# First performer of a token mixer: one image at a time against two at a time, with 64-row and 128-row matrix products grouped

## The diff under test

Two images form a pair, 32 periods in all, written out instead of looped. The features of a patch are split as 128 + 64 rows for each image: the 128-row part reads a slot of one image, and the 64-row part of both images lies in one tile, rows 0 to 63 and 64 to 127, so that their products come in turn on the two halves of the array. All 64-row products of the pair are issued first, then all 128-row ones. The mean and the mean of squares leave the main product (256 columns stay): four products of 32 output rows for each pair (streams) collect sums of four pairs in one bank, eight small products (select) turn them, and 1/sigma is made for four pairs at once. Later steps take both images in one instruction where they can. Ten slots are loaded ahead, in the large tile whose clearing is replaced by the clearing of its borders after the first performer. The second performer keeps its code and loses only the branches of the first.

```diff
+        def load_pair(sp, p):
+            slot, to = slots[:, p % SLOTS, :, :], slot_in[p % 4]
+            if p >= 4:
+                sp.wait_ge(to, 48 * (p // 4))
+            if p >= SLOTS:
+                sp.wait_ge(k["main"], 4 * (p - SLOTS) + 4)
+            src = a["x"][2 * p:2 * p + 2, :, :].rearrange("n p t -> p n t")
+            sp.dma_start(slot[0:2 * PIX, 0:2, 0:XCOLS], src).then_inc(to, 16)
+            sp.dma_start(slot[2 * PIX:P, 0:2, 0:T1], src[EMB:2 * PIX, :, S1:XCOLS]).then_inc(to, 16)
+            sp.dma_start(slot[:, 2, 0:T1], a["x"][2 * p:2 * p + 2, 0:EMB, S1:XCOLS]).then_inc(to, 16)
...
+                load_pair(sp, p)
+            sp.wait_ge(k["y"], NPAIR)
+            for name, s_ in k.items():
+                per_unit = 2 if name in ("stat", "square_mean", "var", "var_eps", "rstd") else NCH if name in ("main", "z") else 1
+                sp.sem_inc(s_, per_unit * two.k0 - counted_in_one(name))
             sp.wait_ge(k["y"], two.k0 + two.units)
             sp.dma_start(pw, a["pw"]).then_inc(t_in, 16)
             sp.dma_start(pb, a["pb"]).then_inc(t_in, 16)
...
+        def pool_back1(pool, p):
+            pool.wait_ge(k["yn"], p + 1)
+            pool.wait_ge(k["vb"], p + 1)
+            nc.gpsimd.tensor_tensor(y_mem[0:NT1, G * EMB * p:G * EMB * (p + 1)].rearrange("p (g e) -> p g e", g=G),
+                                    yn1[0:NT1, :, :], vb1[p % 2][0:NT1, :, :], ALU.add).then_inc(k["y"], 1)
+        def pool_residual1(pool, p):
+            pool.wait_ge(k["z"], 4 * p + 4)
+            if p >= 2:
+                pool.wait_ge(k["y"], p - 1)
+            pjb = one.pjb[0:NT1, :].unsqueeze(1).broadcast_to([NT1, G, EMB])
+            nc.gpsimd.tensor_tensor(vb1[p % 2][0:NT1, :, :], z1[p % 2][0:NT1, :, NW - EMB:NW], pjb, ALU.add
+                                    ).then_inc(k["vb"], 1)
+        def pool_rstd1(pool, b):
+            pool.wait_ge(k["var_eps"], b + 1)
+            if b >= 2:
+                pool.wait_ge(k["z"], 4 * BATCH * (b - 1))
+            r = rstd1[b % 2]
+            nc.gpsimd.tensor_tensor(r[0:NT1, :, :], var_eps1[0:NT1, :, :],
+                                    half1[0:NT1, :].rearrange("p (c i) -> p c i", c=NCH), ALU.pow
+                                    ).then_inc(k["rstd"], 1)
+            pool.wait_ge(k["rstd"], 2 * b + 1)
+            nc.gpsimd.tensor_tensor(r[0:NT1, 3, :], r[0:NT1, 3, :], real3[0:NT1, :].broadcast_to([NT1, 2 * BATCH]),
+                                    ALU.mult).then_inc(k["rstd"], 1)
+        def pool_one(pool):
+            pool.wait_ge(k["w_set"], 2)
+            for p in range(-AHEAD, NPAIR + 2):
+                if 0 <= p - 2:
+                    pool_back1(pool, p - 2)
+                if 0 <= p < NPAIR:
+                    pool_residual1(pool, p)
+                if (p + 2) % BATCH == 0 and 0 <= (p + 2) // BATCH < NBATCH:
+                    pool_rstd1(pool, (p + 2) // BATCH)
...
-            for tile, value in ((ones_sq, 1.0), (neg_half, -0.5), (ln_m, -0.5 * float(np.log(M))),
-                                (xbuf[0], 0.0), (xbuf[1], 0.0), (mp, 0.0)):
+            nc.gpsimd.memset(slots[:, :, :, T1:XW], 0.0).then_inc(zeroed, 1)
+            for tile, value in ((ones_sq, 1.0), (neg_half, -0.5), (ln_m, -0.5 * float(np.log(M))), (half1, -0.5),
+                                (sums1, 0.0), (mp1, 0.0), (sum_weights, 0.0)):
                 nc.gpsimd.memset(tile[:], value)
...
+            maps = y1_all.rearrange("p n (r c) -> p n r c", c=PAD1)
+            nc.gpsimd.memset(maps[:, :, 0:PAD1:PAD1 - 1, :], 0.0)
+            nc.gpsimd.memset(maps[:, :, 1:PAD1 - 1, 0:PAD1:PAD1 - 1], 0.0).then_inc(zeroed, 1)
+            nc.gpsimd.memset(mp, 0.0).then_inc(x_made["zero"], 1)
             pool_mlp(pool, one)
             pool.wait_ge(m["out"], two.m0)
             nc.gpsimd.memset(y2_all, 0.0).then_inc(zeroed, 1)
-            pool.wait_ge(zeroed, 2)
...
+        def act_xsq1(act, p):
+            act.wait_ge(slot_in[p % 4], 48 * (p // 4) + 48)
+            if p >= 2:
+                act.wait_ge(k["streams"], p - 1)
+            nc.scalar.activation(xsq1[p % 2], slots[0:2 * PIX, p % SLOTS, 0:2, 0:XCOLS], ACT.Square
+                                 ).then_inc(k["xsq"], 1)
+        def act_sums1(act, b):
+            act.wait_ge(k["streams"], BATCH * (b + 1))
+            if b:
+                act.wait_ge(k["select"], b)
+            nc.scalar.activation(sums1[:, 0:XCOLS], psum[:, 5, 0:XCOLS], ACT.Copy).then_inc(k["sums"], 1)
+        def act_squares1(act, p, h):
+            act.wait_ge(k["z"], 4 * p + 2 * h + 2)
+            if p:
+                act.wait_ge(k["xd"], 2 * (p - 1) + h + 1)
+            nc.scalar.activation(kqsq1[0:NT1, G * h:G * h + G, :].rearrange("p (g s) e -> p g (s e)", s=2),
+                                 z1[p % 2][0:NT1, NCH * h:NCH * h + NCH, EMB:3 * EMB], ACT.Square).then_inc(k["kqsq"], 1)
+        def act_exp1(act, p):
+            act.wait_ge(k["arg"], p + 1)
+            if p >= 2:
+                act.wait_ge(k["kvq"], p - 1)
+            for side in range(2):
+                last = nc.scalar.activation(e1[p % 2][0:NT1, side, :, :, :].rearrange("p i c m -> p c i m"),
+                                            arg1[0:NT1, :, side, :].rearrange("p (c i) m -> p c i m", i=2), ACT.Exp,
+                                            bias=ln_m[0:NT1, 0:1])
+            last.then_inc(k["e"], 1)
+        def act_copies1(act, p):
+            act.wait_ge(k["kvq"], p + 1)
+            if p:
+                act.wait_ge(k["mp"], p)
+                act.wait_ge(k["yp"], p)
+            nc.scalar.activation(kv1, psum[0:EMB + 1, 4, 0:2 * M].rearrange("p (i m) -> p i m", m=M).unsqueeze(2)
+                                 .broadcast_to([EMB + 1, 2, NCH, M]), ACT.Copy)
+            nc.scalar.activation(qT1, psum[:, 4, KV1:MP1].rearrange("p (i t) -> p i t", i=2), ACT.Copy
+                                 ).then_inc(k["kvq_copied"], 1)
+        def act_mp1(act, p):
+            act.wait_ge(k["mp"], p + 1)
+            for c in range(NCH):
+                rows = slice(M * c, M * c + M)
+                last = nc.scalar.activation(mp1[rows, :, (EMB + 1) * c:(EMB + 1) * (c + 1)],
+                                            psum[rows, 4, MP1:MP1 + 2 * (EMB + 1)].rearrange("p (i e) -> p i e", i=2),
+                                            ACT.Copy)
+            last.then_inc(k["mp_copied"], 1)
+        def act_one(act):
+            act.wait_ge(k["w_set"], 2)
+            act_xsq1(act, 0)
+            for p in range(-AHEAD, NPAIR + 1):
+                if 0 <= p - 1:
+                    act_exp1(act, p - 1)
+                if 0 <= p < NPAIR:
+                    act_squares1(act, p, 0)
+                if p + AHEAD + 1 < NPAIR:
+                    act_xsq1(act, p + AHEAD + 1)
+                if 0 <= p < NPAIR:
+                    act_squares1(act, p, 1)
+                if 0 <= p - 1:
+                    act_copies1(act, p - 1)
+                    act_mp1(act, p - 1)
+                if p + AHEAD < NPAIR and (p + AHEAD) % BATCH == BATCH - 1:
+                    act_sums1(act, (p + AHEAD) // BATCH)
...
+        def dve_z1(dve, p, h, i):
+            b = p // BATCH
+            if h == 0 and i == 0:
+                if p % BATCH == 0:
+                    dve.wait_ge(k["rstd"], 2 * b + 2)
+                if p >= 2:
+                    dve.wait_ge(k["kvq"], p - 1)
+                    dve.wait_ge(k["vb"], p - 1)
+            dve.wait_ge(k["main"], 4 * p + 2 * h + i + 1)
+            for c in (2 * h, 2 * h + 1):
+                at = NW * (c % 2)
+                last = nc.vector.scalar_tensor_tensor(
+                    out=z1[p % 2][0:NT1, 2 * c + i, 0:NW], in0=psum[0:NT1, 2 * i + h, at:at + NW],
+                    scalar=rstd1[b % 2][0:NT1, c, BATCH * i + p % BATCH:BATCH * i + p % BATCH + 1],
+                    in1=bias_1[0:NT1, c // 3, :], op0=ALU.mult, op1=ALU.add)
+            last.then_inc(k["z"], 1)
+        def dve_xd1(dve, p, h):
+            dve.wait_ge(k["kqsq"], 2 * p + h + 1)
+            if p and h == 0:
+                dve.wait_ge(k["arg"], p)
+            nc.vector.tensor_reduce(xd1[0:NT1, NCH * h:NCH * h + NCH, :].rearrange("p g s -> p (g s)"),
+                                    kqsq1[0:NT1, G * h:G * h + G, :], AX_X, ALU.add).then_inc(k["xd"], 1)
+        def dve_arg1(dve, p):
+            dve.wait_ge(k["xd"], 2 * p + 2)
+            dve.wait_ge(k["z"], 4 * p + 4)
+            if p:
+                dve.wait_ge(k["e"], p)
+            nc.vector.scalar_tensor_tensor(out=arg1[0:NT1, :, :, :],
+                                           in0=xd1[0:NT1, :, :].unsqueeze(3).broadcast_to([NT1, G, 2, M]), scalar=-0.5,
+                                           in1=z1[p % 2][0:NT1, :, 0:2 * M].rearrange("p g (s m) -> p g s m", s=2),
+                                           op0=ALU.mult, op1=ALU.add).then_inc(k["arg"], 1)
+        def dve_back1(dve, p):
```

(202 more changed lines are left out.)

161 lines of the change are left out of this document (71 added, 90 removed).

## The computation

```python
def _prm_exp(x, w):
    xd = jnp.sum(x * x, -1, keepdims=True) * 0.5
    wtx = jnp.einsum('btd,md->btm', x, w)
    return jnp.exp(wtx - xd) / jnp.sqrt(jnp.float32(w.shape[0]))

def _performer(x, ...):
    h = _ln(x, n1g, n1b)
    kqv = h @ kqvw + kqvb
    k, q, v = (kqv[..., :EMB], kqv[..., EMB:2 * EMB], kqv[..., 2 * EMB:])
    kp, qp = (_prm_exp(k, wrand), _prm_exp(q, wrand))
    D = jnp.einsum('btm,bm->bt', qp, jnp.sum(kp, 1))[..., None]
    kptv = jnp.einsum('btd,btm->bdm', v, kp)
    y = jnp.einsum('btm,bdm->btd', qp, kptv) / (D + 1e-08)
    y = v + (y @ projw + projb)
    h2 = _ln(y, n2g, n2b)
    return y + (jax.nn.gelu(h2 @ w1 + b1, approximate=False) @ w2 + b2)

t = _unfold(x, 7, 4, 2)      # 64 x 441 x 147
t = _performer(t, *a1)       # the change is in here
```

## The kernel as it stood

| what | us |
|---|---|
| busy in the span: TensorE / VectorE / ScalarE / GpSimd | 1192.0 / 1017.9 / 710.1 / 525.5 |
| from 300 to 430 us (first performer), the same engines | 128.78 / 96.52 / 70.44 / 56.03 |
| granted TensorE clock there, as a share of full speed | 1.00 |
| the first 1/sigma on GpSimd starts at | 55.63 |
| a copy of kv, of qT, and of one quarter of mp (ScalarE) | 0.273, 0.263, 0.217 |
| den, rec and yn of one image (VectorE) | 0.155, 0.178, 0.424 |
| clearing of the 16,928 columns of late (GpSimd) | 14.21, from 7.01 |

### Its profile

One profiled execution on the slowest core, in us unless ns is written; L12 is line 12 of the kernel. 1 busy time (PEld: TensorE's weight loads), 2 busy tenths in 40 slices (PEclk: granted clock), 3 DMA queues, 4 the chain that ended last, 5 costly groups with the idle time before them and its releaser, 6 DMA issues.

```text
span 1386.2 us, 26414 instructions
## 1 busy us (share of the span) xinstructions
PE 1192.0 (86%) x7248; PEld 895.3 (65%) x7248; DVE 1017.9 (73%) x4615; ACT 710.1 (51%) x1885; POOL 525.5 (38%) x583
## 2 busy tenths in 40 slices
PE   2899999999999699589999963788988889889875
PEld 1666666666666366366666641677877778778864
DVE  4377777777777688488888760588888889888972
ACT  0155555555555488556556353455555555456432
POOL 5144444444444477112222250234343444434431
PEclk9899999999999699799999966799999999999987
DMA  1001010100101000000000010000000000000000
GB/s 50 11 26 31 26 31 26 27 29 26 31 26 31 1 1 0 0 1 0 0 0 0 1 43 28 1 1 7 5 3 6 3 6 3 6 4 6 7 6 6
DMA packets 14910, 17.80 MB, mean 13 GB/s; under 512 B 3951, under 2 KB 14256, under 8 KB 14834
## 3 DMA queue, kind: packets, MB, share of 16 engines
q1 hardware_dynamic: 14834, 17.02, 4.5%
HBM read 15.18 MB, written 1.82 MB: 12 GB/s over the span
## 4 chain that ended last, share of the span: by engine, by line
PE 42%; DVE 27%; issue 18%; ACT 5%; SPq 3%; POOL 3%; DMA 1%; ACTq 1%; POOLq 0%; DVEq 0%
PE psum L1290 13%; DVE late L1159 5%; DVE late L1147 4%; PE psum L1305 4%; PE psum L1334 3%; ACT mp L585 2%; PE psum L1316 2%; DVE tapsum L917 2%; DVE late L1079 2%; PE psum L1483 2%; PE psum L1368 2%; PE psum L1382 2%; PE psum L1513 2%; DVE late L1183 1%; SPq L382 1%
## 5 line engine op out<-in xcount | busy, mean ns | idle before, releaser
L1290 PE MATMUL psum<-a_wcat,xbuf 128*126 128x259 f32 (+2 forms) x1664 | 438.8, 398 | 31.7 <-DVE tapsum L917 30.7
L1290 PEld LDWEIGHTS psum<-a_wcat,xbuf 128*126 128x126 f32 (+2 forms) x1664 | 291.3, 192 | 146.2 <-DVE z L905 47.7
L398 POOL TENSOR_TENSOR rstd<-var_eps,neg_half 126x2 f32<-126x2 f32 (+1 forms) x160 | 113.1, 707 | 439.8 <-DVE var_eps L894 439.8
L905 DVE SCALAR_TENSOR_TENSOR z<-psum,rstd,a_bias 126x257 f32<-126x257 f32 (+1 forms) x320 | 140.4, 481 | 78.1 <-POOL rstd L398 68.9
L490 POOL TENSOR_TENSOR late<-late,kmask 96x648 f32<-96x648 f32 x88 | 116.6, 1336 | 162.1 <-ACT late L739 162.0
L1483 PE MATMUL psum<-late 96*108 96x216 f32 x528 | 106.4, 351 | 0.0
L1483 PEld LDWEIGHTS psum<-late 96*108 96x108 f32 x528 | 92.2, 177 | 5.2
L585 ACT ACTIVATE mp<-psum 32x65 f32<-32x65 f32 x320 | 69.1, 216 | 42.8 <-PE psum L1326 40.0
L567 ACT ACTIVATE e<-arg,ln_m 126x256 f32<-126x256 f32 (+1 forms) x80 | 40.7, 508 | 96.2 <-DVE arg L935 96.2
L1159 DVE MATCH_REPLACE8 late<-late 108x36 f32<-108x36 f32 x528 | 87.8, 180 | 0.0
L1147 DVE MAX8 late<-late 108x8 f32<-108x36 f32 x792 | 84.1, 181 | 2.5 <-issue 1.5
(11 more groups left out here) (172 smaller groups left out, 2644.2 us busy)
## 6 DMA issues: line engine op xcount, KB each, us to landing
xbuf<-in_x SPq DMA_DIRECT2D x64, 173.2 KB, 2.3
out<-late SPq DMA_DIRECT2D x22, 81.0 KB
xbuf<-in_wqkv SPq DMA_DIRECT2D x2, 436.5 KB
y_mem<-in_a_w SPq DMA_DIRECT2D x1, 480.0 KB
y_mem<-in_pw SPq DMA_DIRECT2D x1, 480.0 KB
xbuf<-in_wproj SPq DMA_DIRECT2D x2, 168.0 KB
y_mem<-in_blora SPq DMA_DIRECT2D x1, 288.0 KB
a_w<-in_a_w SPq DMA_DIRECT2D x4, 64.0 KB
```

The costliest lines, as they stand in the source:

```text
L398: nc.gpsimd.tensor_tensor(rstd[0:st.nt, two_chunks], var_eps[0:st.nt, two_chunks], neg_half[0:st.nt, two_chunks], ALU.pow).then_inc(k["rst ...
L905: nc.vector.scalar_tensor_tensor(out=z[par][0:nt, i, :], in0=psum[0:nt, i, 0:MEAN], scalar=rstd[0:nt, i:i + 1], in1=st.bias[0:nt, :], op0= ...
L1290: last = nc.tensor.matmul(psum[0:st.nt, c, 0:columns], patches(st, xbuf[par], c, kk), st.wcat_all[0:rows, kk, 0:columns], start=(kk == 0), ...
```

## Forecast, written ahead of the run

The prediction took a ring of dependent steps, 12.4 us a pair, as the bound: 13 us less in 32 pairs, against 18 us more at the start and 3 us at the end, giving 1396 us, between 1360 and 1440.

## Timing with the edit

Slower: a run takes 6.3% more time than it did.

The kernel took 1474.25 us (median of 4 runs, 1473.6 to 1474.87) against 1387.19 us before in the same comparison: a ratio of 1.0627, 95% interval 1.0609 to 1.0646. It is slower, and outside the forecast range. The profiled execution's span is 1471.8 us against 1386.2 us.

What follows compares the result with a forecast made beforehand.

Steps and rivals of the forecast that it cites:

- The start: Before the first z: ten slots (some 6.9 MB) loaded ahead of the second performer's weights, plus the 32-column power: 18 us more.
- The power itself: 1/sigma made as a power over 32 columns, before the first z: about 6.5 us.
- The ring: Each pair's chain from output product through back step, z, squares, copies, mp and main products: 12.4 us, 0.4 us less than before.
- about 9.5 us of work: TensorE's own work for a pair of images, estimated to fall to 9.5 us.
- the expected 13 us of gain: Over 32 pairs, 12.4 us each instead of 12.8 us: 13 us less.
- The halves of the array: 64-row products side by side: sixteen instructions cost 1.65 us; without overlap the ring is 14 us, the time about 1448 us.
- 3 (end): At the end of the changed stage: 3 us more.

## Afterwards

### Why the prediction was wrong

**The main cause of the slower kernel is its start.** The second performer's weights are loaded behind ten pairs of input slots, and every engine needs them before the first performer begins. TensorE's first product of that stage moved from 48.5 to 94.0 us, and VectorE's first back step (the division behind the first output product) from 71.5 to 130.6 us: 59.1 of the 85.6 us by which the profiled execution grew. With only the order of the loads changed, weights first, the kernel took 1428.52 us instead of 1474.25 us: 45.7 us of the 87 us lost come from that order.

**The start was foreseen, but mis-sized.** The forecast allowed 18 us for weights behind 6.9 MB of slots and for 1/sigma as a power over 32 columns; up to the first back step it was 59.1 us. This is the step that failed most: the term counted the bytes and gave them no rate. One of a pair's three loads, two images' 64 rows into 128 partitions, ran at 48 GB/s, so that ten pairs took 53 us (8.6 to 61.5 us). Split into one load per image, with the order unchanged, the loads ran at mostly 240 to 300 GB/s, the start cost 26.6 us instead of 59.1 us, and the kernel took 1439.4 us. The other thing missed is the filling of the longer pipeline, 13.6 us more from the first product to the first back step (6.4 us of it because that step now closes two images' work instead of one's). The power itself took 5.4 us, against 6.5 us forecast.

**The ring was right, its clock was not in the sum.** The forecast put the products of a pair into a ring (output product, back step, second half of the scaled products z, squares, copies of kv and qT, the projection product mp, main products), added 12.4 us at full clock and expected a small gain. The ring is real: with the copies put ahead of the squares a pair takes 9.93 us instead of 13.27 us and the kernel 1368.52 us. As it stands, but at full clock, it takes 11.8 us, a little less than forecast. But the same sum holds a gap of 2.5 us in which TensorE has nothing to do, and after it the granted clock was 0.50. In the pair with a 15.07 us period mp, the 64-row and the first 128-row products then took some 3.3 us more (15.07 less 11.8). With six products whose results nobody uses in the gap the granted clock was 1.00 and the kernel took 1434.07 us, 40.2 us less. The forecast took its prices from a trace whose TensorE was busy for 128.78 of 130 us at a clock of 1.00, while its own sum (about 9.5 us of work in a ring of 12.4 us) said that it would pause. So the expected 13 us of gain became a loss of 10.6 us between the first and the last back step, or 17 us if the one image is counted that this stretch no longer holds. The copies' order is worth more than all that was lost (105.7 us), but most of its cost stood in the forecast's ring.

The Trainium skill, TensorE: Matmul & The Clock Gate, Part 1 (What's actually happening), has an idle array at 1.2 GHz and a busy one at 2.4 GHz; the rows agree, with 0.50 behind the gap and 1.00 where it was filled.

**The halves of the array do work side by side.** The forecast gave the sixteen 64-row instructions half the time of the 128-row ones, 1.65 us. At full clock they took 1.92 us, of which about 0.33 us is a pause before the first 128-row product, where the tile size changes, against 3.3 us for sixteen of 128 rows. One instruction lasts equally long in both forms (0.376 and 0.379 us), but sixteen of them start in half the time. The Trainium skill, TensorEngine Tiling (Array Packing), Key Properties, says that tiles run in parallel and that a change of the tiling mode drains the engine. These numbers show the first; the pause, 0.33 us and 0.65 us at half clock, fits the second, but no run tests its cause. At that size it costs little beside the ring.

**Not foreseen at all: 13.3 us in the tail**, the attention blocks, whose code the change leaves alone. The forecast has no term for it. In the two traces VectorE's waits before the tail's statistics that end with no visible releaser grew, as these lines of the waits show (us in total, times, longest), the kernel before first, the changed one second.

```profile
DVE late L1066 <- issue: 19.1, 7, 2.9
```
```profile
DVE late L1286 <- issue: 27.1, 7, 4.0
```

TensorE, with the same 3708 instructions in the tail, was busy there for 452.5 instead of 442.0 us, at a mean granted clock of 0.91 instead of 0.94. The tail took 536.7 to 538.5 us in all five variations too, against 523.7 us before, so it depends on none of the parts that were varied. Why these waits grew was not tested and stays open.

The account: forecast -13 (pairs) + 18 (start) + 3 (end) = +8 us; measured +10.6 (pairs) + 59.1 (start) + 2.6 (end) + 13.3 (tail) = +85.6 us. With both costs taken away, weights first and copies early, the kernel took 1318.97 us, 5% less than before: the grouped products are the better core, and the order around them made the kernel slower.

### What to carry to other kernels

When a sum of waits shows that an engine pauses in each period, price what comes behind the pause at the clock that the traces show after pauses, not at that of a trace without them. When loads are moved ahead, ask what stands behind them in the same queue, and at what rate each one's shape runs; read the first use of the late ones, not only the bytes. An instruction placed one step too late on a side engine (here two copies behind a square) can cost more than the rewrite of the products gains.

### What the runs showed of the hardware that was not expected

- More work made the kernel faster: 12 extra TensorE instructions in three of four pairs, whose results nobody uses, took 40.2 us off; the granted clock behind them was 1.00, and 0.50 behind the 2.5 us gap that they filled.
- Two images' 64 rows in one load moved at 48 GB/s with a DMA share of about 0.1; as two loads, one per image, the ten pairs' loads ran at a share above 0.9.
- 13.3 us appeared in a tail of unchanged code; the cause is open.
